# Gate logits of a mixture of experts as eight more columns of two projections, with a newly searched order

### Which function is being tuned?

```python
x = x + cross_attention(layernorm(x), ctx, ctx, mask)      # 16 heads, 77 keys
z = layernorm(x)                                           # x is 4 x 512 x 128
y1 = ln(z + mha(z))                                        # attention over the 4 batches, 4 heads
y2 = ln(y1 + moe(y1))                                      # 8 experts, top 1, capacity 256
x = x + y2
x = x + top_k_attention(layernorm(x), ctx, ctx)            # top 32 of 77 keys
x = x + channel_mix(layernorm(x))

def mha(x):                       # qkv = in-projection, softmax, out-projection
    qkv = x @ w.T + b
    ...
    return o @ ow.T + ob
def moe(x):
    gates = softmax(x @ wg)       # the gate logits, 8 per token
    idx = argmax(gates)           # then a running count per expert against the capacity
```

### Which lines change?

The gate's weights are multiplied into the input and output projections once (`igw`, `ogw`, and the bias terms `ibg`, `obg`). The input projection then makes 392 columns in place of 384, the last 8 being the residual's part of the logits, and the output projection 136 in place of 128, spread over banks M0 and M1. GpSimd adds the bias to the residual's part (`zgb`), and VectorE adds the two parts after `res`. The transposes of `oo`, their copy and the logit matmuls go. ORDER is a new string.

```diff
-        qkv = sb("qkv", [P, B, 3 * D])
+        qkv = sb("qkv", [P, B, 3 * D + E])
...
-        ooT = sb("ooT", [P, B, P])
+        inw_all = weights[:, D:4 * D + E]
+        outw_all = weights[:, 4 * D + E:5 * D + 2 * E]
+        inb_all = rows[:, D:4 * D + E]
+        owT = sb("owT", [P, P])
+        obg = sb("obg", [P, E])
+        zg = sb("zg", [P, NJ, B, E])
+        lga = sb("lga", [P, 2, B, E])
...
+        proj_ps = psM[:, :, 0:2 * (D + E)].rearrange("p n (c w) -> p n c w", w=D + E)
...
+            def zgb(j):
+                e.wait_ge(s["q_stored"], B * (j + 1))
+                hold(e, "ow_act", 3)
+                e.tensor_tensor(zg[:, j], qkv[:, :, 3 * D:3 * D + E], obg[:, None, :].broadcast_to([P, B, E]), ALU.add).then_inc(s["zg_made"], 1)
...
+            def owc(_):
+                e.wait_ge(s["ow_pe"], 1)
+                e.activation(owT[:], T1[:, 0:P], ACT.Copy).then_inc(s["ow_act"], 1)
+
+            def ogc(_):
+                e.wait_ge(s["ow_pe"], 2)
+                e.activation(Wt["ogw"], M1[:, 0:E], ACT.Copy).then_inc(s["ow_act"], 1)
+                e.activation(obg[:], M1[:, E:2 * E], ACT.Copy).then_inc(s["ow_act"], 1)
...
-            def oT(j):
-                e.wait_ge(s["y_turned"], j + 1)
-                hold(e, "lg_made", j)
-                e.activation(flat(ooT), T1, ACT.Copy).then_inc(s["y_T"], 1)
...
+                hold(e, "zg_made", j)
+                e.scalar_tensor_tensor(qkv[:, b], psM[:, b % 2, 0:3 * D + E], rstd["z"][:, b:b + 1], inb_all, ALU.mult, ALU.add).then_inc(s["q_stored"], 1)
...
-                e.tensor_tensor(oo[:], M1.rearrange("p (b d) -> p b d", b=B), zob[:], ALU.add).then_inc(s["m_res"], 1)
+                e.tensor_tensor(oo.rearrange("p (n c) d -> p n c d", n=2), proj_ps[:, :, :, 0:D], zob.rearrange("p (n c) d -> p n c d", n=2), ALU.add)\
+                    .then_inc(s["m_res"], 1)
+                e.wait_ge(s["zg_made"], j + 1)
+                hold(e, "g_step", 6 * j - 11)
+                e.tensor_tensor(lga[:, j % 2].rearrange("p (n c) w -> p n c w", n=2), proj_ps[:, :, :, D:D + E],
+                                zg[:, j].rearrange("p (n c) w -> p n c w", n=2), ALU.add).then_inc(s["m_res"], 1)
...
-                e.tensor_tensor(lgs[:], lg_ps.rearrange("p (b e) -> p b e", b=B), wide(rstd["y"]), ALU.mult).then_inc(s["g_step"], 1)
+                e.tensor_tensor(lgs[:], lga[:, j % 2], wide(rstd["y"]), ALU.mult).then_inc(s["g_step"], 1)
...
-                    mm(psM[:, n, 0:3 * D], zT[:, b], Wt["inw"], start=True, stop=True).then_inc(s["q_made"], 1)
+                    mm(psM[:, n, 0:3 * D + E], zT[:, b], inw_all, start=True, stop=True).then_inc(s["q_made"], 1)
...
+            def owt(i):
+                hold(e, "weights_in", 32)
+                bank_free(e, "T1", f"owt@{i}")
+                tr(T1[:, 0:P], Wt["outw"], ident).then_inc(s["ow_pe"], 1)
+
+            def ogm(i):
+                e.wait_ge(s["ow_act"], 1)
+                hold(e, "wg_copied", 3)
+                bank_free(e, "M1", f"ogm@{i}")
+                mm(M1[:, 0:E], owT[:], wgc[:], start=True, stop=True)
+                mm(M1[:, E:2 * E], Cl["ob"].broadcast_to([P, P]), wgc[:], start=True, stop=True).then_inc(s["ow_pe"], 1)
+
             def proj(j):
                 hold(e, "m_oT", j + 1)
+                hold(e, "ow_act", 3)
+                bank_free(e, "M0", f"proj@{j}")
                 bank_free(e, "M1", f"proj@{j}")
                 for b in range(B):
-                    ins = mm(M1[:, b * D:(b + 1) * D], moT[:, b], Wt["outw"], start=True, stop=True)
+                    ins = mm(proj_ps[:, b // 2, b % 2], moT[:, b], outw_all, start=True, stop=True)
                 ins.then_inc(s["m_proj"], 1)
-
-            def yturn(j):
-                hold(e, "m_res", j + 1)
-                bank_free(e, "T1", f"yturn@{j}")
-                turn4(T1, oo, "y_turned")
-
-            def logits(j):
-                hold(e, "y_T", j + 1)
-                hold(e, "wg_copied", 2)
-                bank_free(e, "M0", f"lg@{j}")
-                for b in range(B):
-                    ins = mm(lg_ps[:, b * E:(b + 1) * E], ooT[:, b], wgc[:], start=True, stop=True)
-                ins.then_inc(s["lg_made"], 1)
...
```

More of the change, by code:

```diff
@@ L52 @@
 CONSTS = dict(before=P, prio=E, prec=PART * NT, notfirst=1, blk1=HG, heads=H, headrow=D, lastrow=P)
-WEIGHTS = dict(wo0=D, inw=3 * D, outw=D, wk1=D, wq1=D, wr=D, wk=D, wv=D, wg=E)
-COLS = dict(bq=1, bk=1, bv=1, mur=1, muk=1, g1=1, b1=1, kprio=KEYS)
-ROWS = dict(bo=D, inb=3 * D, ob=D, g1=D, b1=D, g2=D, b2=D)
+WEIGHTS = dict(wo0=D, inw=3 * D, igw=E, outw=D, ogw=E, wk1=D, wq1=D, wr=D, wk=D, wv=D, wg=E)
+COLS = dict(bq=1, bk=1, bv=1, mur=1, muk=1, g1=1, b1=1, ob=1, kprio=KEYS)
+ROWS = dict(bo=D, inb=3 * D, ibg=E, ob=D, g1=D, b1=D, g2=D, b2=D)
 def parts(ap, widths):
@@ L249, in build @@
         pv = pv_flat.rearrange("p (h n) -> p h n", n=VE)
-        lg_ps = M0[:, 0:B * E]
+        lg_ps = M0[:, 0:2 * E]
         pos_ps = M0[:, 0:PART * E]
@@ L357, in zbias @@
                 e.wait_ge(s["z_n"], B * (j + 1))
-                hold(e, "m_res", j)
+                hold(e, "m_res", 2 * j)
                 e.tensor_tensor(zob[:], zt[:], Rw["ob"][:, None, :].broadcast_to([P, B, D]), ALU.add).then_inc(s["zb_made"], 1)
+            def zgb(j):
+                e.wait_ge(s["q_stored"], B * (j + 1))
+                hold(e, "ow_act", 3)
+                e.tensor_tensor(zg[:, j], qkv[:, :, 3 * D:3 * D + E], obg[:, None, :].broadcast_to([P, B, E]), ALU.add).then_inc(s["zg_made"], 1)
             def qk(u):
@@ L451, in weigh @@
                 e.tensor_tensor(p1.rearrange("p (h k) -> p h k", k=KEYS)[:, heads], dif[:, t, heads], ex1[:, t, heads], ALU.mult).then_inc(s["p_part"], 1)
-            walk(e, dict(hnormp=hnormp, znormp=znormp, kfill=kfill, hroot=hroot, xbias=xbias, zroot=zroot, zbias=zbias, qk=qk, total=total, yroot=yroot, uroot=uroot, vroot=vroot, froot=froot, ynorm=ynorm, xown=xown, less=less, x2p=x2p, xd=xd, xp=xp, weigh=weigh))
+            walk(e, dict(zgb=zgb, hnormp=hnormp, znormp=znormp, kfill=kfill, hroot=hroot, xbias=xbias, zroot=zroot, zbias=zbias, qk=qk, total=total, yroot=yroot, uroot=uroot, vroot=vroot, froot=froot, ynorm=ynorm, xown=xown, less=less, x2p=x2p, xd=xd, xp=xp, weigh=weigh))
         @block.scalar
@@ L474, in wgcc @@
                 e.wait_ge(s["wg_made"], 1)
+                hold(e, "weights_in", 32)
                 e.activation(wgc[:], lg_ps[:, 0:E], ACT.Copy).then_inc(s["wg_copied"], 1)
                 e.activation(wgb[:], lg_ps[:, E:2 * E], ACT.Copy).then_inc(s["wg_copied"], 1)
+                e.activation(Wt["igw"], lg_ps[:, 0:E], ACT.Copy).then_inc(s["wg_copied"], 1)
+            def owc(_):
[5 more added lines that the diff above has]
+                e.activation(obg[:], M1[:, E:2 * E], ACT.Copy).then_inc(s["ow_act"], 1)
             def wixc(_):
@@ L673, in _ @@
             walk(e, dict(hnorm=hnorm, znorm=znorm, k0c=k0c, k1c=k1c, wgcc=wgcc, wt=wt, w12c=w12c, hT=hT, hqT=hqT, expA=expA, exp=exp, ca=ca, cb=cb, cc=cc, aT=aT, zTc=zTc,
-                         mexp=mexp, mT=mT, oT=oT, gexp=gexp, gTc=gTc, gsc=gsc, ggc=ggc, wixc=wixc, wqxc=wqxc, lT=lT, q1c=q1c, keepS=keepS, exp1=exp1, pc=pc,
+                         mexp=mexp, mT=mT, owc=owc, ogc=ogc, gexp=gexp, gTc=gTc, gsc=gsc, ggc=ggc, wixc=wixc, wqxc=wqxc, lT=lT, q1c=q1c, keepS=keepS, exp1=exp1, pc=pc,
                          hsc=hsc, hexp=hexp, hwc=hwc, hcol=hcol, fT=fT, acts=acts))
@@ L818, in qs @@
                 hold(e, "z_rstd", 2 * j + 2)
-                e.scalar_tensor_tensor(qkv[:, b], psM[:, b % 2, 0:3 * D], rstd["z"][:, b:b + 1], Rw["inb"], ALU.mult, ALU.add).then_inc(s["q_stored"], 1)
+                hold(e, "zg_made", j)
+                e.scalar_tensor_tensor(qkv[:, b], psM[:, b % 2, 0:3 * D + E], rstd["z"][:, b:b + 1], inb_all, ALU.mult, ALU.add).then_inc(s["q_stored"], 1)
             def red(u):
@@ L855, in res @@
                 e.wait_ge(s["zb_made"], j + 1)
-                hold(e, "y_turned", j)
                 hold(e, "y_n", 3 * min(j, PART) - 1)
-                e.tensor_tensor(oo[:], M1.rearrange("p (b d) -> p b d", b=B), zob[:], ALU.add).then_inc(s["m_res"], 1)
+                e.tensor_tensor(oo.rearrange("p (n c) d -> p n c d", n=2), proj_ps[:, :, :, 0:D], zob.rearrange("p (n c) d -> p n c d", n=2), ALU.add)\
[4 more added lines that the diff above has]
+                                zg[:, j].rearrange("p (n c) w -> p n c w", n=2), ALU.add).then_inc(s["m_res"], 1)
             def ystats(j):
-                e.wait_ge(s["m_res"], j + 1)
+                e.wait_ge(s["m_res"], 2 * j + 1)
                 statistics("y", j, [oo[:, b] for b in range(B)])
@@ L866, in gate @@
                 wide = lambda ap: ap[:, :, None].broadcast_to([P, B, E])
-                e.wait_ge(s["lg_made"], j + 1)
+                hold(e, "m_res", 2 * j + 2)
                 hold(e, "wg_copied", 2)
@@ L1222, in f @@
                     hold(e, "z_T", j + 1)
```

(70 more changed lines are left out.)

6 lines of the change are left out of this document (3 added, 3 removed).

### Where does the old version spend its time?

How to read it: one execution, slowest core, us unless ns; L and a number is a source line. 1 busy time by engine, 2 the same in 40 slices (tenths; PEclk the granted TensorE clock), 3 DMA queues, 4 the chain that set the end, 5 groups by cost and what they waited for, 6 DMA issues and landing times.

```text
span 224.8 us, 4295 instructions; the slowest of 8 cores (222.7 to 224.8 us)
## 1 busy us (share of the span) xinstructions
PE 197.0 (88%) x1383; PEld 144.8 (64%) x1383; DVE 180.9 (80%) x730; ACT 109.3 (49%) x332; POOL 97.3 (43%) x138
## 2 busy tenths in 40 slices
...
DMA packets 2662, 8.09 MB, mean 36 GB/s; under 512 B 635, under 2 KB 1488, under 8 KB 2384
## 3 DMA queue, kind: packets, MB, share of 16 engines
...
...
## 4 chain that ended last, share of the span: by engine, by line
PE 40%; DVE 35%; POOL 4%; issue 3%; ACT 1%; POOLq 0%; DVEq 0%
PE psM L1196 12%; DVE w1T L962 9%; DVE top L960 8%; PE psT L1184 5%; PE psM L1225 4%; PE psS L1172 3%; PE psT L1239 3%; POOL prod L366 3%; PE psT L1070 3%; PE psM L1133 2%; DVE vals L850 2%; PE psM L1210 2%; PE psM L1246 1%; DVE top L778 1%; PE psM L1332 1%
## 5 line engine op out<-in xcount | busy, mean ns | idle before, releaser
L1196 PE MATMUL psM<-vblk,pT 128*128 128x81 f32 (+1 forms) x320 | 37.9, 272 | 0.0
L1196 PEld LDWEIGHTS psM<-vblk,pT 128*128 128x128 f32 (+1 forms) x320 | 37.1, 192 | 1.0 <-issue 1.0
L528 ACT ACTIVATE e<-psS,top 128x77 f32<-128x77 f32 x128 | 29.4, 349 | 4.9 <-DVE top L778 4.9
L1388 PE MATMUL psT<-warm_in 128*128 128x512 bf16 x84 | 22.9, 381 | 7.1 <-DVE top L960 3.5
L778 DVE TENSOR_REDUCE top<-psS 128x8 f32<-128x616 f32 x32 | 24.6, 792 | 5.3 <-PE psS L1172 5.2
L366 POOL TENSOR_TENSOR prod<-qkv 128x512 f32<-128x512 f32 x16 | 20.3, 1290 | 10.5 <-DVE qkv L819 9.1
L1184 PE MATMUL psT<-early,e 128*128 128x128 f32 (+1 forms) x160 | 23.0, 274 | 1.6 <-DVE vblk L738 1.0
L1184 PEld LDWEIGHTS psT<-early,e 128*128 128x128 f32 (+1 forms) x160 | 18.1, 141 | 7.2 <-issue 5.3
L1388 PEld LDWEIGHTS psT<-warm_in 128*128 128x128 bf16 x84 | 6.6, 97 | 19.5 <-DVE top L960 7.1
L826 DVE TENSOR_REDUCE sc<-prod 128x16 f32<-128x512 f32 x16 | 10.8, 679 | 4.7 <-POOL prod L366 4.7
L960 DVE MAX8 top<-w1T 128x8 f32<-128x77 f32 x96 | 14.5, 223 | 0.0
...
## 6 DMA issues: line engine op xcount, KB each, us to landing
...
```

Source lines behind the costliest of these rows:

```text
L528: ins = e.activation(e0[:, u % 2, h * KEYS:(h + 1) * KEYS], scores_ps[:, h // HG, h % HG], ACT.Exp, bias=top0[:, u % 2, h:h + 1])
L1196: ins = mm(pv_thrice[:, :, at:at + VB], pT[0:CHUNK[c], u % 2, c], v[:, None, :].broadcast_to([CHUNK[c], 3, VB]), start=(c == 0), stop=(c = ...
L1388: mm(T0, warm_in[:], warm_in[:, None, :].broadcast_to([P, 4, P]), start=True, stop=True, skip_group_check=True)
```

### How fast was the old version?

| what | value |
|---|---|
| time, median of 3 runs | 227.48 us (227.07 to 227.88) |
| the profiled execution | 226.57 us, span of its slowest core 224.8 us |
| PE busy | 197.0 us (88%) |
| DVE busy | 180.9 us (80%) |
| ACT busy | 109.3 us (49%) |
| POOL busy | 97.3 us (43%) |
| chain that ended last | PE 40%, DVE 35%, POOL 4%, issue 3% |

### What was predicted before the run?

The prediction took TensorE as the bound from 66 to 127 us. Savings of 3.5 us (about 3.1 in blocks 0 and 1, 0.4 in block 2) less 1.0 us added gave 2.5 us less: 225.0 us, range 221.8 to 228.2 us.

### Faster or slower?

The kernel now needs 2.2% more time.

The changed kernel is slower: 232.43 us (median of 4 runs) against 227.62 us, a ratio of 1.022, 95% interval [1.017, 1.027]. So the loss is clear of noise; whether it is as much as 2% is open. Ratios are taken from undisturbed runs alone, each against runs of the kernel before from the same session, so they need not equal the quotient of two medians.

The account below looks back on a forecast made before the run.

Parts of the forecast that it names:

- 1.56 us of TensorE per block: Transposes of oo and logit matmuls removed per block; in TensorE-bound blocks 0 and 1, about 3.1 us should come off.
- The bank wait of block 2: Block 2's logits sit in M0; the next input projection waits 0.43 us for that bank's reader; credited 0.4 us.
- The new order: The changed order of steps over the kernel could add to the gain or eat it; counted as zero with a spread.
- Block 3 gained nothing: In block 3 the gate's first step waits for rstd_y, not for the logits, so no gain was claimed.
- The eight added columns: 8 more columns on each input and output projection, together about 0.3 us of the TensorE-bound stretch, an estimate.
- VectorE's new add: One small VectorE add per block, expected near the 0.19 us of the logits' scaling.
- The rival named ahead: Output projection needs both M banks; about 1 us lost there per block and a worse-fitting order give 229 us; slower: 0.18.
- The rival's other half: The output projection's reader also waits for GpSimd's gate term; part of the about 1 us lost in each of four blocks.

### Why was the prediction wrong?

The forecast was 225.0 us (221.8 to 228.2); the kernel took 232.43 us.

**The step that failed: 1.56 us of TensorE per block taken as time off the path.** TensorE was 97 to 99% busy from 66 to 127 us, and the prediction took that as the bound, so that about 3.1 us of removed transposes and logit matmuls in blocks 0 and 1 would come off the end. With this work left out of the old kernel in all four blocks and nothing else changed, nothing came off. The stretch from the first sum of cross attention and input to the cross attention's last value matmul, which holds block 0's share, stayed at 69.9 us (70.0 before); the third matmul of block 3's input projection, behind the shares of blocks 0 to 2, began 108.3 us after the first value matmul, as before. TensorE only waited longer for VectorE, 1.57 us in place of 0.76 us ahead of the second group of expert-weight products. A second path was as long: in the kernel before, the chain that ended last is TensorE for 29.9 of the 36 us from 85 to 121 us, and block 0's transposes and logit matmuls lie on it with 0.44 and 0.81 us; with them left out, the chain has no TensorE step from 87.3 to 119.5 us, only VectorE and GpSimd.

**The bank wait of block 2, credited with 0.4 us, was worth nothing.** With the logits gone from bank M0, the input projection of block 3 began 4.4 us earlier (128.44 against 132.84 us, 0.8 us of it an earlier start), and its third matmul then waited 4.16 us for VectorE to store the first results.

**What the sum left out: the clock, which is the largest single cause of the slowdown.** The removed matmuls had also kept TensorE busy. In the changed kernel it stands still for up to 1.8 us near 128 us and for 2.1 to 2.5 us near 142 us, where the kernel before had no gap above 1.1 us from 108 us on. All eight cores then ran at half clock (1.2 in place of 2.4 GHz) between 140 and 150 us, four already near 128 us, and the same 16 expert matmuls took 3.48 us in place of 2.05 us. The stretch from the last value matmul to block 3's sum `oo` grew from 32.5 us to between 33.9 and 35.7 us. With 44 constant matmuls put into the gaps of the changed kernel, no core fell between 25 and 220 us, the stretch came to 32.0 us on every core, and the ratio to the kernel before went from 1.022 to 1.011 (229.61 us). The cleanest proof is on the old kernel: leaving out the logits' TensorE work alone gave 1.017 (231.42 us), and 20 constant matmuls in the two gaps it opened gave 1.003 [0.999, 1.007] (227.41 us); there TensorE still waited 1.15 us behind the longer row of constant matmuls, so they hid no gain. The Trainium skill, "TensorE: Matmul & The Clock Gate", section "What's actually happening", states two levels of TensorE's clock, 1.2 and 2.4 GHz; the trace agrees, with 0.50 and 1.00 in whole stretches and values between only where both occur.

**The new order, counted as zero with a spread, is the rest, together with the new steps.** At full clock, the changed kernel with its gaps filled takes 1.6 us less than the old one from the first value matmul to the first sum of cross attention and input (21.8 against 23.4 us), 1.9 us more to the last value matmul (71.9 against 70.0), 0.9 us more from block 3's `oo` to its choice of expert (6.1 against 5.2), and 1.3 us more in the last stage (61.1 against 59.8). All stages behind the first value matmul come to 1.5 us more on core 0; the mean span of all cores is 2.5 us longer, so about 1.0 us (an estimate from these two) lies in the loading of the inputs, where cores differ by more, and stays open. The old code in the new order (229.25 us, ratio 1.009) shows the same at the start and the end (21.6 and 61.2 us) and 71.0 us between, so the last stage's 1.3 us are the order's, and about 0.9 of the 1.9 us came with the new code (two expert steps stood elsewhere in that run, so this split is not exact). Half clock near 196 to 200 us cost 0.2 us at most: the last stage is 61.1 to 61.3 us with it and 61.1 us without. Which of the moved steps cost the 1.0 us before the last value matmul and the 1.3 us in the last stage was not tried.

**Block 3 gained nothing, as forecast**: its gate waits for the reciprocal root on GpSimd, before for 1.54 us, after for 0.97 us, and the way from `oo` to the choice of expert grew from 5.2 us to between 5.3 and 5.7 us, on one core to 6.4 us. The eight added columns were sized well: the median matmul of the input projection went from 486 to 492 ns and that of the output projection from 275 to 279 ns, 32 of each, 0.3 us together as estimated; VectorE's new add takes 0.18 us.

**The rival named ahead, 229 us by waits for the two banks of the output projection, had the right side and not the main cause.** On the core of the page the value matmul behind block 1's projection waited 0.75 us for the new reader of its bank; the large gaps ended on ScalarE's copy of expert weights (1.82 us) and VectorE's gate step (2.50 us). The rival's other half, a wait for GpSimd's gate term, showed at full clock: in block 3 VectorE's add waited 0.73 us for it. The new code put into the old order by hand took 237.35 us, so the new steps did need an order of their own.
